# A graph-attention layer with a mixture of experts: two programs made one, the router of 20 token tiles placed in the last attention block, and token numbers scattered instead of token rows

### Which function is being tuned?

```python
x = x + gat(layernorm(x), adj, W_w, W_b, a)          # x: 4096 x 256, adj: 4096 x 4096
x = x + moe(layernorm(x), Wg, bg, W1, b1, W2, b2, Ws1, bs1, Ws2, bs2)

def gat(x, adj, W_w, W_b, a):                        # 8 heads of 32
    h = (x @ W_w.T + W_b).reshape(Bn, H, D)
    e = leaky_relu(s_src[:, None, :] + s_dst[None, :, :], 0.2)
    e = where(adj[:, :, None] == 0, -1e9, e)
    attn = softmax(e, axis=1)
    return elu(einsum('ijh,jhd->ihd', attn, h).reshape(Bn, H * D))

def moe(x, ...):                                     # 8 experts, 2 per token, hidden 1024
    weights, selected = top_k(x @ Wg + bg, 2)
    weights = softmax(weights)
    out = sum over the two experts of weight * (relu(x @ W1[e] + b1[e]) @ W2[e] + b2[e])
    return out + 0.5 * (relu(x @ Ws1 + bs1) @ Ws2 + bs2)
```

### What does the change do?

- One program in place of two; the expert part's tiles share memory with attention tiles that are no longer needed.
- The conversion of the 36 weight units takes blocks 1 and 2, with two buffers instead of three.
- In block 3 VectorE normalizes the first 20 token tiles, with a reciprocal square root in 15 small steps, and TensorE transposes them and computes their logits, two pairs per head. Their top two are chosen in the last two heads.
- TensorE goes from the last head to the shared slots. The closing of block 3, the last 12 tiles, the ranks and the slot maps are dealt out between the steps of shared slots 0 to 7. ScalarE also writes the high halves of the hidden units in those slots.
- GpSimd scatters token numbers (4 bytes) instead of rows (1 KB), those of 20 tiles first. SyncE loads the numbers of each slot (39 loads, the last 37 awaited together), and GpSimd gathers the rows of each routed slot with two indirect transfers.

```diff
-WB = 3
+WB = 2
+TA = 20
+LG = 4
...
@@ sync
-                if g < Z_STEPS:
-                    sp.dma_start(xs_dram[g * Z_ROWS:(g + 1) * Z_ROWS, :].rearrange("(r p) c -> p r c", p=P),
...
+                for u, n in units_of(g):
+                    sp.wait_ge(S["wlo_ok"], u + 1)
+                    sp.dma_start(w16_dram[u].rearrange("p l c -> p (l c)"), w16[u % WB].rearrange("p l c -> p (l c)")).then_inc(w16_out[u % WB], 16)
...
+                if 3 * H <= g < 3 * H + TA // LG:
+                    store_rows(g - 3 * H)
...
+        sp.wait_ge(S["wts_ok"], 1)
+        sp.wait_ge(S["pos_ok"], 3)
+        for e in range(3):
+            load_expert(e, "we_in")
+        sp.wait_ge(S["sc_done"], 16 * 2 * NT)
+
+        def load_ids(m, done):
+            r = sp.value_load(rmap[0:1, bass.ds(m, 1)], min_val=0, max_val=ROW_SLOTS - 1)
+            sp.dma_start(ids_sb[:, bass.ds(m, 1), :].rearrange("p a u -> p (a u)"), id_dram[bass.ds(r * SLOT, SLOT), :].rearrange("(u p) o -> p (u o)", p=P)).then_inc(S[done], 16)
+
+        with sp.Fori(0, 2) as m:
+            load_ids(m, "ids0_in")
+        with sp.Fori(2, MOE_SLOTS) as m:
+            load_ids(m, "ids_in")
...
@@ gpsimd
-        pool.wait_ge(S["pos_ok"], 1)
-        for t in range(NT):
-            for k in range(2):
-                nc.gpsimd.indirect_dma_start(out=xs_dram, out_offset=bass.IndirectOffsetOnAxis(ap=pos_i[:, k, t:t + 1], axis=0),
-                                             in_=xhl[:, t, :, :].rearrange("p l d -> p (l d)"), in_offset=None).then_inc(S["sc_done"], 16)
...
+        def scatter_ids(t0, t1):
+            for t in range(t0, t1):
+                for k in range(2):
+                    nc.gpsimd.indirect_dma_start(out=id_dram, out_offset=bass.IndirectOffsetOnAxis(ap=pos_i[:, k, t:t + 1], axis=0),
+                                                 in_=idt[:, t:t + 1], in_offset=None).then_inc(S["sc_done"], 16)
...
+        pool.wait_ge(S["pos_ok"], 1)
+        scatter_ids(0, TA)
+        pool.wait_ge(S["pos_ok"], 2)
+        scatter_ids(TA, NT)
+
+        pool.wait_ge(S["ids0_in"], 32)
+        for m in range(MOE_SLOTS):
+            if m == 2:
+                pool.wait_ge(S["ids_in"], 16 * (MOE_SLOTS - 2))
+            pool.wait_ge(S["t_done"], SH_A + m)
+            for u in range(SUB):
+                nc.gpsimd.indirect_dma_start(out=xs[:, u, :, :].rearrange("p l d -> p (l d)"), out_offset=None, in_=xn_dram,
+                                             in_offset=bass.IndirectOffsetOnAxis(ap=ids_sb[:, m, u:u + 1], axis=0)).then_inc(S["xg_in"], 16)
...
@@ tensor
+                if 1 <= h3 <= TA // LG:
+                    k = 2 * (h3 - 1)
+                    if n == 0:
+                        if k:
+                            route_pair(k - 1)
+                        else:
+                            pe.wait_ge(S["cst"], 3)
+                        transpose_pair(k)
+                    if n == 4:
+                        route_pair(k)
+                        transpose_pair(k + 1)
...
+        ranks(0, TA)
+        for s in range(SH_A):
+            slot_first(s, E)
+            if s + 1 < SH_A:
+                transposes(s + 1)
+            else:
+                transposes(s + 1, False)
+            k = TA // 2 + (0, 0, 0, 2, 2, 4, 6)[min(s, 6)]
+            if s in (3, 5, 6):
+                route_pair(k - 1)
+            if s in (2, 4, 5):
+                transpose_pair(k)
+            slot_second(s, E)
...
@@ scalar
+            for f in (2 * k, 2 * k + 1):
+                hidden(s, e, f, False).then_inc(S["relu_ok"], 1)
+            if high:
+                hidden(s, e, 2 * k, True)
+                hidden(s, e, 2 * k + 1, True).then_inc(S["hi_ok"], 1)
...
@@ vector
+                if h3 == 0 and n < 5:
+                    inverse_std(n, slice(0, 16))
...
+                if 0 <= h3 < TA // LG:
+                    if n == 6:
+                        normalize(h3)
+                    if n == 7:
+                        split_low(h3)
...
+        def close_block(s, k):
+
+            if s == 0:
+                if k == 0:
+                    denominators(slice(NT - IT, NT), IT)
+                    post_done(divide(rows_of(0), 4))
...
+            if s == 1:
...
+                if k == 2:
+                    positions(0)
...
+            if s == 6 and k == 3:
+                for i in range(13):
+                    top_two(1, i)
...
+            if s == 7:
+                if k == 0:
+                    positions(1)
+                if k == 1:
+                    slot_maps()
...
+                if k == 3:
+                    rows_of_results()
...
+        for s in range(SH_A):
+            for k in range(4):
+                split_hidden(s, k, False)
+                close_block(s, k)
+            shared_end(s, s * SUB, s)
```

More of the change, by code:

```diff
@@ L55 @@
 SH_B = SH_A + MOE_SLOTS
-N_ROWS = SLOTS * SLOT
+CAP = N
+ROW_SLOTS = E * CAP // SLOT
+TA = 20
+LG = 4
+RSQRT_SEED = 1597463007.0
 XS = 16.0
@@ new lines, in layer, with sb @@
+    idt = kept("idt", [P, NT], I32)
+    iota_i = rmap
+    consts = kept("consts", [P, 120])
+    iota_f = consts[:, 0:MOE_SLOTS]
+    desc = consts[:, 39:47]
+    base = consts[:, 47:63].rearrange("p (r e) -> p r e", e=E)
+    k256 = consts[:, 63:79]
+    bg_sb = consts[:, 79:87]
+    wgf = consts[:, 87:103]
+    wg = consts[:, 104:120].bitcast(F16).rearrange("p (l c e) -> p l c e", l=2, e=E)
+    pos_y = consts[:, 0:2 * NT].bitcast(I32).rearrange("p (k t) -> p k t", k=2)
+    with ExitStack() as first:
+        def sb(name, shape, dt=F32):
+            return first.enter_context(nc.sbuf_tensor(name, shape, dt))
+        be = sb("be", [P, NT, H])
+        comb = sb("comb", [P, IT, 2, VC])
+        d_cur = sb("d_cur", [P, 2, 2, NT])
+        st2 = sb("st2", [P, 2, 6])
+        fl = sb("fl", [P, 2, D])
+        wext = sb("wext", [P, DC, CW])
+        wn_sb = sb("wn_sb", [P, DC, D])
+        acol = sb("acol", [P, 2])
+        ablk = sb("ablk", [P, DC, S0])
+        bcol = sb("bcol", [P, DC])
+        bext = sb("bext", [1, CW])
+        bias = sb("bias", [P, CW])
+        ones = sb("ones", [P, P])
+        ident = sb("ident", [P, P])
+        stats = sb("stats", [P, NT, 6])
+        mv = sb("mv", [P, NT, 2])
+        rstd = sb("rstd", [P, NT])
+        var = sb("var", [P, NT])
+        tmp = sb("tmp", [P, NT])
+        st_sb = sb("st_sb", [H, 2, 4 * P])
+        dmx = sb("dmx", [P, H])
+        dmxa = sb("dmxa", [P, H])
+        dcol = sb("dcol", [P, H, 2, NT])
+        fw = sb("fw", [P, 2, NT, H])
+        lnc = sb("lnc", [P, 1])
+        zeros = sb("zeros", [P, 64], I32)
@@ new lines, in layer, with sb @@
+    with ExitStack() as second:
+        def sb(name, shape, dt=F32):
+            return second.enter_context(nc.sbuf_tensor(name, shape, dt))
+        b2_sb = sb("b2_sb", [P, E + 1, D])
+        xs = sb("xs", [P, SUB, 2, D], F16)
+        xt = sb("xt", [P, 2, DC, SLOT], F16)
+        hf = sb("hf", [P, FC // 2, SLOT])
+        hh = sb("hh", [P, 2, FC, SLOT], F16)
+    VB = 2 * NT * VW * 2
+    SB_ = 2 * BI * 4
+    GAP = VB + SB_
+    WBUF = 3 * EW * 2 - 4 * NT * VW
+    v_cur = region(0, VB // 2, F16).rearrange("p (q t w) -> p q t w", q=2, w=VW)
@@ L129, in gat, with temp, te @@
     v16 = wbuf[:, VN:2 * VN].bitcast(F16).rearrange("p (t w) -> p t w", w=VW)
-    zeros = sb("zeros", [P, 2 * D], F16)
+    used = [0]
+    def temp(n, dt=F32):
+        o = WBUF + used[0]
+        used[0] += 4 * n
+        assert used[0] <= 4 * NT * VW
+        return region(o, n * 2 if dt == F16 else n, dt)
+    def te(v):
+        return v.rearrange("p (t e) -> p t e", e=E)
+    xtt = [temp(4 * DC * P // 2, F16).rearrange("p (u l c n) -> p u l c n", u=2, l=2, c=DC) for _ in range(2)]
+    tri, ones2 = temp(P), temp(P)
+    logit, one0, one1, both, scan0, scan1 = [temp(TA * E) for _ in range(6)]
+    scr = temp(MOE_SLOTS * E)
+    big = temp(2 * NT * E)
+    top, mark, gap, posf = temp(NT), temp(NT), temp(NT), temp(NT)
+    rs2, var2, tmp2 = temp(NT), temp(NT), temp(NT)
+    cnt, ends, ends2, room = temp(E), temp(E), temp(E), temp(E)
     acc = [[ps(f"acc{q}{k}", [P, BANK]) for k in range(3)] for q in range(2)]
@@ L160, in gat @@
     adj_in = [sem(f"adj_in{k}") for k in range(STAGE)]
+    g_in = [sem(f"g_in{k}") for k in range(4)]
     adj_v = adj_t.rearrange("b (n k) p i -> b n p k i", k=2)
@@ L248, in _ @@
                     sp.dma_start(s_cur[:, q, :], s_dram[h2:h2 + 1, b2 * BI:(b2 + 1) * BI].broadcast_to([P, BI])).then_inc(sc_in[q], 16)
[L249 to L253, removed]
+        sp.wait_ge(S["pe_done"], LAST * NG)
+        sp.dma_start(x3, x[(NT - IT) * P:N, :].rearrange("(t p) d -> p t d", p=P)).then_inc(S["x3_in"], 16)
@@ new lines, in _ @@
+        sp.wait_ge(S["pe_done"], LAST * NG + NG)
+        sp.wait_ge(S["hp_ok"], 2 * NB * H)
+        sp.dma_start(b2_sb[:, :, :], b2_all.rearrange("(a e) d -> a e d", a=1).broadcast_to([P, E + 1, D])).then_inc(S["b2_in"], 16)
+        sp.wait_ge(S["xst_out"], 16 * (TA // LG))
```

(218 more changed lines are left out.)

782 lines of the change are left out of this document (354 added, 428 removed).

### What does the profiler show before the change?

How to read it: one execution, slowest core, us unless ns; L and a number is a source line. 1 busy time by engine, 2 the same in 40 slices (tenths; PEclk the granted TensorE clock), 3 DMA queues, 4 the chain that set the end, 5 groups by cost and what they waited for, 6 DMA issues and landing times. The chain is left out here.

```text
span 1602.3 us, 54549 instructions
## 1 busy us (share of the span) xinstructions
PE 1437.8 (90%) x22670; PEld 1335.0 (83%) x22671; DVE 1206.0 (75%) x1999; ACT 1054.5 (66%) x1296; POOL 147.1 (9%) x152
## 2 busy tenths in 40 slices
PE   7668999999999999999999179969999999999984
PEld 5568999999999999999999168968888888888873
DVE  5799999899999999998988786534445445445476
ACT  0189999999999999999999143324334334334331
POOL 0000000000000000000000126710000000000275
PEclk9979999999999999999999569989999999999997
DMA  8766465676675766653440393351111111111254
GB/s 303 265 229 242 181 236 191 224 268 227 226 267 202 263 251 214 251 189 129 170 168 32 90 353 130 128 197 40 52 39 52 52 39 52 52 39 52 70 162 148
DMA packets 118519, 259.33 MB, mean 162 GB/s; under 512 B 23441, under 2 KB 73874, under 8 KB 113362
## 3 DMA queue, kind: packets, MB, share of 16 engines
q1 hardware_dynamic: 111664, 239.94, 42.4%
q0 software_dynamic: 6144, 16.79, 3.3%
q10 hardware_dynamic: 546, 0.13, 0.1%
HBM read 191.68 MB, written 65.14 MB: 160 GB/s over the span
## 5 line engine op out<-in xcount | busy, mean ns | idle before, releaser
L324 PE MATMUL acc<-v_cur,masks 128*128 128x132 f16 x8192 | 741.8, 223 | 61.2 <-DVE masks L620 42.3
L324 PEld LDWEIGHTS acc<-v_cur,masks 128*128 128x128 fp8e4 x8192 | 723.7, 98 | 76.4 <-DVE masks L620 53.0
L394 ACT ACTIVATE masks<-s_cur,d_cur 128x1024 fp8e4<-128x1024 f32 x704 | 737.8, 1137 | 1.4 <-PE acc L326 1.3
L978 ACT ACTIVATE hf<-ps_h,b_sb 128x256 f32<-128x256 f32 x440 | 184.4, 470 | 386.9 <-PE ps_h L916 364.6
L326 PE MATMUL acc<-v_cur,x_sb 128*128 128x66 f16 x4096 | 370.2, 195 | 2.2 <-issue 2.2
L326 PE MATMUL acc<-v_cur,masks 128*128 128x66 f16 x4096 | 367.8, 194 | 1.3 <-issue 1.3
L326 PEld LDWEIGHTS acc<-v_cur,x_sb 128*128 128x128 fp8e4 x4096 | 362.7, 99 | 2.1 <-issue 2.0
L326 PEld LDWEIGHTS acc<-v_cur,masks 128*128 128x128 fp8e4 x4096 | 360.4, 98 | 2.4 <-issue 2.3
L933 PE MATMUL ps_y<-w_sb,hh 128*128 (+1 forms) x2640 | 306.5, 278 | 13.2 <-DVE hh L1040 13.2
L933 PEld LDWEIGHTS ps_y<-w_sb,hh 128*128 128x128 f16 x2640 | 260.5, 100 | 47.4 <-DVE hh L1040 7.9
L916 PE MATMUL ps_h<-xt,w_sb 128*128 128x256 f16 x2640 | 298.5, 274 | 1.1 <-ACT xt L966 1.1
(11 more groups left out here) (170 smaller groups left out, 797.4 us busy)
## 6 DMA issues: line engine op xcount, KB each, us to landing
stage<-adj_t SPq DMA_DIRECT2D x64, 1024.0 KB, 10.2
v_cur<-v_dram SPq DMA_DIRECT2D x30, 1056.0 KB, 4.8
wbuf<-w_all SPq DMA_DIRECT2D x36, 512.0 KB, 5.0
w_dram<-wbuf SPq DMA_DIRECT2D x36, 512.0 KB, 3.3
w_sb<-w_dram SPq DMA_DIRECT2D x9, 2048.0 KB, 12.8
s_cur<-s_dram SPq DMA_DIRECT2D x32, 512.0 KB, 6.2
xs<-xs_dram SPq DMA_DIRECT2D x53, 256.0 KB, 2.7
xs_dram<-zeros SPq DMA_DIRECT2D x26, 384.0 KB, 12.1
```

Of the source, the lines that this page charges most:

```text
L324: nc.tensor.matmul(acc_tile(q, it, 0, VW), m_ring[:, slot, it * P:(it + 1) * P], v_cur[:, q, j, :], start=(j == 0 and it % 3 == 0), stop=F ...
L394: nc.scalar.activation(m_ring[:, j % (RING * GJ), :], s_cur[:, q, :], ACT.Relu, bias=d_cur[:, q, 1, j:j + 1], scale=STEP, saturate=False). ...
L978: nc.scalar.activation(hf[:, f % 4, :], ps_h[f // 2][:, (f % 2) * SLOT:(f % 2 + 1) * SLOT], ACT.Relu, bias=bias, scale=XS / (XS * WS)).the ...
```

### What were the times without the change?

| | us |
|---|---|
| time, median of 3 (range) | 1604.63 (1601.33 to 1606.82) |
| time of the profiled execution | 1604.01 |
| its span in the profile | 1602.3 |
| TensorE busy | 1437.8 (90%) |
| VectorE busy | 1206.0 (75%) |
| ScalarE busy | 1054.5 (66%) |
| GpSimd busy | 147.1 (9%) |
| 64 row scatters (line 851), busy | 64.1 |
| 64 result gathers (line 859), busy | 62.4 |

### Did it help?

The kernel now needs 5.0% more time.

The changed kernel takes 1686.63 us (median, 1678.2 to 1689.11), the kernel before 1604.29 in the same session: ratio 1.0505, 95% interval 1.0464 to 1.0546. It is 82 us slower. The profiled execution has a span of 1685.7 us against 1602.3.

What follows compares the result with a forecast made beforehand. The prediction took three stretches in a row as the bound: attention with ScalarE full, block 3's closing and router, and a row-load wait before the routed slots. 1602 - 48 + 31 = 1585 us profiled, 1587 timed, range 1556 to 1618.

Steps and rivals of the forecast that it cites:

- Attention would end at 899 us: End of attention, before near 883 us: 13 us of added ScalarE passes and 3 us in block 3 move it to about 899.
- 13 us of conversions: Blocks 1 and 2: 12 more ScalarE passes for weight conversion at 1.05 us each add 13 us.
- 3 of router work: Block 3: ten router pairs bring transposes, matmuls and copies, TensorE becomes the limit there, given 3 us.
- The first shared slot would start at once when attention ends: After attention: first shared slot starts at about 899 us instead of 947, 48 us gained.
- VectorE's dealt-out work, router matmuls and clock would cost 39 us over the ideal: Shared slots: half of about 60 us VectorE work holds TensorE up, 30 us, plus 9 for router matmuls and lowered clock.
- Scatter, index load and gather would exceed their cover by 5 us: Before the first routed slot: 24 scatters (30 us), index load and gather exceed two covering shared slots by about 5 us.
- The remaining 37 number loads would cost 10 us: After the first two index loads: the remaining 37 cost an estimated 10 us.
- strongest counter-case: Before the third routed slot: 37 serial loads, over 1 us each, all awaited; VectorE's chain hides nothing; 1625 us; slower overall 0.27.
- The routed slots and the end would stay as they are: From the first routed slot to the end: routed slots and result gathers untouched, about 523 us.

### Why was the prediction wrong, point by point?

The prediction was 1587 us, a gain; measured were 1686.6 us, 82 more than before. The main cause is the way of the token numbers through DRAM. Their scatter wrote four bytes beside four bytes, was slow to land and slowed the large transfers beside it; and 39 small loads, issued one after the other by SyncE, stood ahead of what the routed slots need. With the numbers placed 64 bytes apart the kernel took 1647.9 us, with their loads also spread between the result stores 1608.6, which is 5 or 6 us above the kernel before instead of 82. The prediction's sum of 1585 us for the span missed 1685.7 by 101, in four terms.

- **Attention would end at 899 us, by 13 us of conversions and 3 of router work.** It ended at 926.9, and the first shared slot began at 926.2, 27 later than forecast. Missing was a wait, not work: with two buffers in place of three ScalarE waited 26.6 us for weights to be loaded. Issuing the loads from GpSimd's idle queue left the wait at 28.3 us and the time at 1686.5; a third buffer removed it, ended attention at 904.4 and gave 1659.4 us. The buffer count stood in the first line of the diff, and the prediction priced only the added ScalarE passes. (Its 1.05 us for a pass is right, 1053 ns in block 3 before, but the row that it names shows mask passes of 1137 ns.) Of the 43 us by which attention ends later than before, 22.5 belong to the two buffers; that the other 20.5 are the conversions and the router matmuls, forecast at 16, was not tested by itself. No run joins the third buffer with the two cures of the number path, so what the three give together is not known.
- **The first shared slot would start at once when attention ends.** Right: 926.2 us, while the last reduction runs. The gap of 63.0 us before (883.9 to 946.9) is gone, and apart from 2 us at the end this is the whole gain of the change.
- **VectorE's dealt-out work, router matmuls and clock would cost 39 us over the ideal.** From slot 0 to the middle of slot 9 the ideal is 9.5 slots of 10.93 us, 104; measured were 155.5, which is 52 over. With the numbers 64 bytes apart it was 142.5, 39 over, as forecast. That the sum agrees is partly luck: of these 39 us TensorE stood idle for 23, where 30 were forecast for VectorE's work, and was busy 16 us beyond the ideal, where 9 were forecast for router matmuls and clock. The other 13 us go with the scatter's neighbouring writes, in part as gaps with no wait shown: from 979 to 995 us, while the first scatters ran, TensorE was busy 10 of 16 us, and 15 of 16 in the same stretch with the numbers apart.
- **Scatter, index load and gather would exceed their cover by 5 us.** They stopped TensorE for 44.3 us. The 24 scatters were issued in 32 us, close to the forecast of 30; the main step that failed is the one behind it, that they land as row scatters do. The last one needed 29.95 us, where the row scatters before had a median of 2.4. Moving 6.3 MB of expert loads out of its way still left 16.92 us; 64 bytes of distance left 2.13. So the slowness is a matter of neighbouring writes, and the expert loads beside them add to it. The Trainium skill (DMA: Bandwidth & Descriptors, Specifications) says that a transfer of under 512 bytes makes the DMA engine read, modify and write. By size alone the four-byte writes would have been slow at either distance, and writes of the same size landed in 2.13 us once they stood apart, so their size alone is not the cause. Whether it is such a read and write back of bytes that neighbours share, no run here shows. The term of 5 us was too small besides: with the landing cured TensorE still stood still for 15.2 us, 10 more than forecast. The prediction's own 30 us of issue are already 8 more than two shared slots of 10.9 us, before anything lands or is loaded; from the first of the 24 issues to the gathered rows it took 43.3 us with the numbers apart, and TensorE ran out of work after 28.
- **The remaining 37 number loads would cost 10 us.** They cost 28.4 us of standstill, and 30 with the slower restart. The prediction's own strongest counter-case had this mechanism right, over 1 us each and all awaited by the third routed slot, though its 1625 us fell 62 short. Measured were 58.8 us for 39, 1.5 us each. This is the pace at which SyncE issues them, and not the time of the transfer: a load lands 2.1 us after its issue, and the next is issued before that. The Trainium skill (DMA: Bandwidth & Descriptors, Anatomy of one DMA) gives about 2.0 us as the fixed part of a transfer that GpSimd issues; these are issued by SyncE, and took 2.1. Splitting the wait into groups gave back only 10 us in the median, because the first result store stood behind the same loads and VectorE waited 29.5 us for it; with the numbers apart, moving the loads between the stores removed the standstill.
- **The routed slots and the end would stay as they are.** Right: from the third routed slot to the end 501.6 us before, 499.4 after.

That the change is a loss thus rests on transport, not on its main idea. The gap of 63 us was won; attention, the dealt-out work and the two standstills took 146 us.

### What carries over to other kernels?

When a transfer is replaced by one with a smaller payload, price its landing and what it does to its neighbours, not only its issue: the issue here cost the same per instruction (1.0 us), and the landing of the last one went from 2.4 to 30 us until the small writes were moved apart. A queue that issues many small loads in a row delays whatever stands behind them, so cure the order of issue, not the wait that happens to show it. And when a change lowers a number of buffers, ask for each engine how long before its use a buffer comes free, even where the bytes and the work are unchanged.

### What did the runs show of the hardware?

- Scattered four-byte writes to neighbouring addresses of DRAM (3072 of them, in 24 indirect transfers) took 30 us to land after the last issue beside three expert loads, 16.9 us with no large transfer beside them, and 2.1 us, also with none beside, when they stood 64 bytes apart. In the 16.9 us the DMA engines' records show almost nothing (a share of 0.00, 64 packets), so by these records the writes do not wait for busy DMA engines. Which unit holds the writes up was not tested.
- They slow other traffic: three expert loads of 2 MB landed in 51.9 us (median) beside them and in 13.7 us beside the same writes 64 bytes apart. A store of 0.5 MB beside the first scatters is the second case: from 953 to 979 us the packets of its queue took 51.9% of the DMA engines' time, and 6.1% with the numbers apart, for the same 0.5 MB.
- Such a period hides in the totals. In the 52.5 us before the first routed slot the DMA engines were 0.78 busy and moved 96 GB/s; in 1050 to 1083 us of the kernel with the numbers apart they reached over 400 GB/s in single slices.
- A load with an address from a register, in a loop on SyncE, took 1.5 us from one issue to the next for 1 KB (39 in 58.8 us), though the issuing instruction itself took 0.39 us.
